# Attention norm from f32 sums over key blocks, one-column products, and scaling in the output's add

## Chip, cores, metric

The kernel runs on all 8 cores of one Trainium2 chip, one batch row of 512 tokens on each core, and nothing is exchanged between cores. The metric is the device time in microseconds of the slowest core. Engines are TensorE (PE; its weight loads are PEld), VectorE (DVE), ScalarE (ACT), GpSimd (POOL) and SyncE (SP), which only issues transfers.

## What is computed

A block of two layers with two mixers and two mixtures of experts. Only the first mixer matters here: attention with squared scores, 8 key heads, 2 query heads for each, head size 128, over 512 tokens of 256 features.

```python
qk = jnp.einsum('bthd,bshd->bhts', q, k) * scale
a = qk ** DEG                                   # DEG = 2
a = jnp.where(causal, a * jnp.exp(gate), 0.0)
norm = jnp.sum(a, axis=-1) + 1e-06
y = jnp.einsum('bhts,bshd->bthd', a, v)
y = y / jnp.transpose(norm, (0, 2, 1))[..., None]
...
return y.reshape(B, T, H * R * D) @ Wc + bc
```

Its output multiplies, after a SiLU, what the first mixture of 32 experts and 2 shared ones gives; the second layer follows (a gated running sum with a convolution, then 16 routed and 4 shared expert pieces).

## The kernel before

All products are made to full f32 precision out of three f32r products: each operand is split into a high part (ScalarE, an activation Copy) and a low part (VectorE or GpSimd, a subtraction), and `product3` (L113) adds high x high, high x low and low x high in PSUM. That rules the work of the other engines: nearly every tile that TensorE reads was written by ScalarE and then by VectorE or GpSimd.

Each engine has its own program, with an order written out by hand; semaphores tie them together. The attention stage is the loop over 8 key heads `h` in each of them (TensorE L804, ScalarE L1050, VectorE L1506, GpSimd L1645), with two query heads `q` inside, so 16 pairs `i = 2h + q`.

- `project` (L534) makes one of q0, k, q1 of a head, six matmuls of 512 columns into one of two banks. `scores` (L547) gives the scores, keys on partitions and queries on columns, in three tiles for a query head: key block 0 (512 columns), key block 1 (384), and the rest (block 2's 256; for q = 0 also block 3 of both query heads). VectorE multiplies each by the decay (`apply_decay`, L1333), ScalarE squares it twice, to `a_hi` and to the f32 tile `att` (`square`, L921), GpSimd subtracts to `a_lo` (`a_low`, L1604).
- `weigh_high` and `weigh_low` (L564, L588) add V times these to y in `acc_ps`, features on partitions, tokens on columns. `norm_high` and `norm_low` (L580, L598) do the same with a block of ones in place of V, four matmuls each of 512, 384, 256 and 128 columns, so that the norm stands on all 128 partitions in `norm_ps`.
- The norm is inverted by ScalarE (`log_norm`, `invert`: Ln, then Exp of its negative), and corrected by one Newton step on VectorE (`newton_a`, `newton_b`, L1343); `divide` (L1355) scales y in PSUM. Only then is y split (`y_high`, `y_low`) and multiplied with Wc.
- `output` (L605) adds the four query heads of two key heads into one bank, 24 matmuls of 256 columns for each half of the tokens; `add_output` (L1365) adds the bank to `mixed` in one instruction of 512 columns. There are 8 of them. The last two stand in `last_output` (L848), between the first expert products.

What sets the order around the change: TensorE's program runs from step to step of these, the first expert products (`z_products`) fill the last head, and `values(1, ...)` (L518), the second half of V, the first. VectorE's steps of the first router (`ROUTE`, L1321) stand one in each of heads 1 to 5. GpSimd also makes the causal masks of the next head's decay (`mask`, L1589) and the low parts of weight pieces (`split_lo`, L1582). SP loads, for each head, the row of gate sums (`load_g`), a weight piece (`load_w`) and the head's rows of Wc (`load_wc`), each after the slot is free. `split_wc` (L1324) splits Wc with both inputs in SBUF.

## Time and profile before

| | |
|---|---|
| time of the runs | median 370.78 us of 3 (370.23 to 371.06) |
| the profiled execution | 370.83 us, span of its slowest core 369.1 us |
| spans of the 8 cores | 366.4 to 369.1 us |
| granted TensorE clock | 0.996 to 0.999 of full |
| busy in the span | PE 355.5 us, PEld 313.7, DVE 251.7, ACT 236.6, POOL 205.2 |
| attention heads | from about 28 to 169 us of the span |

A span runs from a core's first to its last instruction. In a row of the timeline the first number is the start in us from the span's start, the second the length in us; the length of a matmul takes in its way through the array, so that matmuls overlap, and what one costs is the distance to the start of the next (its step). The same holds, by about 0.1 us, for instructions of VectorE. A bracket at the end of a row names the idle time ahead of it and who ended it. `x4` is four merged instructions. An f32 matmul leaves two records.

### The profile page before, as it was taken

Reading aid. Unit: us, or ns where it says so; the run is one execution under the profiler, and the core shown is the slowest. Engines: PE = TensorE matmul, PEld = TensorE weight load, DVE = VectorE, ACT = ScalarE, POOL = GpSimd, SP = SyncE. Lnnn points to the kernel's source line nnn. Section 1 sums busy time; section 2 is a strip of 40 time slices with the busy share of each in tenths; the row PEclk is TensorE's granted clock in tenths of the full one; section 3 lists DMA queues with packets and bytes.
Section 4 is the critical chain, followed back from the end, with each engine's and each line's share of the span. In section 5 each row is a group of like instructions: output and inputs, shape, how many; then the busy total and the mean of one; then the engine's idle time right before and its main releaser. Section 6 shows DMA issues by size and latency. Waiting matters only on the chain.

```text
span 369.1 us, 5888 instructions; the slowest of 8 cores (366.4 to 369.1 us)
## 1 busy us (share of the span) xinstructions
PE 355.5 (96%) x2055; PEld 313.7 (85%) x2055; DVE 251.7 (68%) x464; ACT 236.6 (64%) x440; POOL 205.2 (56%) x187
## 2 busy tenths in 40 slices
PE   7999999999999999999999999999999999999993
PEld 6768888899999999999999889988998768888882
DVE  3494489978697977777675667576557859835443
ACT  2556898888888786747666567564858444645431
POOL 1633757847465666607777788771324555647521
PEclk9999999999999999999999999999999999999998
DMA  6324320311212101183877687964202276565101
GB/s 163 84 106 115 70 75 28 101 71 30 59 30 57 59 0 31 18 216 118 226 203 193 184 194 189 215 165 129 87 1 87 56 260 154 162 141 164 79 0 57
DMA packets 17676, 40.41 MB, mean 109 GB/s; under 512 B 2576, under 2 KB 3568, under 8 KB 17648
## 3 DMA queue, kind: packets, MB, share of 16 engines
q1 hardware_dynamic: 17648, 40.05, 40.6%
q8 instruction: 16, 0.26, 0.3%
q14 instruction: 12, 0.10, 0.1%
HBM read 39.40 MB, written 0.64 MB: 108 GB/s over the span
## 4 chain that ended last, share of the span: by engine, by line
PE 70%; DVE 9%; DMA 7%; ACT 7%; POOL 4%; issue 2%; SPq 1%; DVEq 0%; POOLq 0%; ACTq 0%
PE ring_ps L114 12%; PE ring_ps L115 11%; PE ring_ps L116 11%; PE acc_ps L114 5%; PE acc_ps L116 5%; PE acc_ps L115 5%; DMA w_raw<-in_w_e 3%; PE acc_ps L595 3%; PE one_ps L602 3%; PE acc_ps L578 3%; PE one_ps L586 3%; PE one_ps L114 2%; PE acc_ps L577 2%; PE one_ps L116 2%; PE one_ps L115 2%
## 5 line engine op out<-in xcount | busy, mean ns | idle before, releaser
L1586 POOL TENSOR_TENSOR w_lo<-w_raw,w_hi 128x512 fp32r<-128x512 f32 (+1 forms) x44 | 69.9, 1593 | 40.1 <-ACT w_hi L872 31.3
L114 PE MATMUL ring_ps<-xn_hi,w_hi 128*128 128x512 f32 (+1 forms) x184 | 72.2, 393 | 1.4 <-DVE scratch L1405 0.9
L1607 POOL TENSOR_TENSOR a_lo<-scratch,a_hi 128x512 fp32r<-128x512 f32 (+2 forms) x48 | 55.6, 1178 | 29.2 <-ACT scratch L931 29.2
L115 PE MATMUL ring_ps<-xn_lo,w_hi 128*128 128x512 f32 (+1 forms) x184 | 70.3, 382 | 0.0
L116 PE MATMUL ring_ps<-xn_hi,w_lo 128*128 128x512 f32 (+1 forms) x184 | 70.1, 381 | 0.0
L1618 POOL TENSOR_TENSOR scratch<-scratch 128x512 f32<-128x512 f32 x32 | 44.1, 1379 | 26.2 <-ACT scratch L962 26.1
L872 ACT ACTIVATE w_hi<-w_raw 128x512 fp32r<-128x512 f32 (+1 forms) x58 | 42.1, 729 | 3.7 <-DMA w_raw<-in_w_e 3.3
L114 PEld LDWEIGHTS ring_ps<-xn_hi,w_hi 128*128 128x128 f32 x184 | 34.7, 189 | 7.7 <-DVE scratch L1405 1.3
L116 PEld LDWEIGHTS ring_ps<-xn_hi,w_lo 128*128 128x128 f32 x184 | 34.6, 188 | 7.0
L1341 DVE TENSOR_TENSOR ring_ps<-ring_ps,scratch 128x512 f32<-128x512 f32 (+2 forms) x48 | 28.4, 604 | 17.6 <-PE ring_ps L116 15.0
L115 PEld LDWEIGHTS ring_ps<-xn_lo,w_hi 128*128 128x128 f32 x184 | 34.8, 189 | 4.9 <-issue 0.2
L955 ACT ACTIVATE a_hi<-scratch 128x512 fp32r<-128x512 f32 x20 | 12.7, 633 | 35.6 <-DVE scratch L1405 29.0
L1618 POOL TENSOR_TENSOR scratch<-scratch,v_hi 128x512 f32<-128x512 f32 x15 | 20.2, 1345 | 27.1 <-ACT scratch L979 23.4
L929 ACT ACTIVATE a_hi<-ring_ps 128x512 fp32r<-128x512 f32 (+2 forms) x48 | 25.5, 531 | 7.8 <-DVE ring_ps L1341 7.3
L962 ACT ACTIVATE scratch<-ring_ps 128x512 f32<-128x512 f32 x34 | 20.2, 595 | 14.7 <-PE ring_ps L116 14.7
L1405 DVE TENSOR_TENSOR ring_ps<-scratch,ring_ps 128x512 f32<-128x512 f32 x32 | 22.2, 694 | 9.6 <-POOL scratch L1618 9.4
L114 PE MATMUL acc_ps<-w_hi,a_hi 128*128 128x256 f32 x96 | 27.3, 284 | 0.7 <-DVE a_lo L1378 0.7
L116 PE MATMUL acc_ps<-w_hi,a_lo 128*128 128x256 f32 x96 | 27.2, 283 | 0.0
L115 PE MATMUL acc_ps<-w_lo,a_hi 128*128 128x256 f32 x96 | 27.2, 283 | 0.0
L931 ACT ACTIVATE scratch<-ring_ps 128x512 f32<-128x512 f32 (+2 forms) x48 | 25.7, 535 | 0.0
L1405 DVE TENSOR_TENSOR scratch<-scratch,ring_ps 128x512 f32<-128x512 f32 x15 | 10.3, 685 | 20.6 <-POOL scratch L1618 20.5
L1378 DVE TENSOR_TENSOR a_lo<-ring_ps,a_hi 128x512 fp32r<-128x512 f32 x24 | 16.5, 690 | 9.5 <-ACT a_hi L955 9.0
(274 smaller groups left out, 976.0 us busy)
## 6 DMA issues: line engine op xcount, KB each, us to landing
w_raw<-in_w_e SPq DMA_DIRECT2D x34, 256.0 KB, 4.6
scratch<-gates SPq DMA_DIRECT2D x16, 512.0 KB, 6.2
w_raw<-in_w_e SPq DMA_DIRECT2D x20, 384.0 KB, 3.8
v_hi<-gates SPq DMA_DIRECT2D x8, 512.0 KB, 6.5
w_raw<-in_w_qk SPq DMA_DIRECT2D x8, 384.0 KB, 5.2
wc_raw<-in_w_c SPq DMA_DIRECT2D x8, 256.0 KB, 2.7
scratch<-g_rows SPq DMA_DIRECT2D x7, 256.0 KB, 4.5
w_raw<-in_w_v SPq DMA_DIRECT2D x4, 256.0 KB, 4.2
```

What stands on the lines that cost most here:

```text
L114: pe.matmul(out, w_hi, x_hi, start=first, stop=False)
L115: pe.matmul(out, w_hi, x_lo, start=False, stop=False)
L116: return pe.matmul(out, w_lo, x_hi, start=False, stop=last)
L872: act.activation(w_tile(w_hi, p), w_raw[:, p % RAW_SLOTS, 0:width], ACT.Copy).then_inc(w_hi_ready, 1)
L929: act.activation(a_hi[:, there], score, ACT.Square, scale=DH ** -0.5).then_inc(a_hi_ready, 1)
L931: act.activation(att[:, there], score, ACT.Square, scale=DH ** -0.5).then_inc(squared, 1)
L962: act.activation(e_act[:, e % E_SLOTS], ex0.z_bank(e), ACT.Relu).then_inc(ex0.act_ready, 1)
L1341: dve.tensor_tensor(score, score, decay[:, h % 2, at:at + width], ALU.mult).then_inc(decayed, 1)
L1405: dve.tensor_tensor(h_out, act_in, z_in, ALU.mult).then_inc(ex.h_ready, 1)
L1586: pool.tensor_tensor(w_tile(w_lo, p), w_raw[:, p % RAW_SLOTS, 0:width], w_tile(w_hi, p).bitcast(F32), ALU.subtract).then_inc(w_lo_pool, 1)
L1607: pool.tensor_tensor(a_lo[:, at:at + width], att[:, at:at + width], a_hi[:, at:at + width].bitcast(F32), ALU.subtract).then_inc(a_ready, 1)
L1618: pool.tensor_tensor(act_io, act_io, ex.e_gate[:, r % (2 * ex.pairs)], ALU.mult).then_inc(ex.gated, 1)
```

## The change

The norm is no longer made by ones times a_hi and a_lo. The blocks of `att` (f32) that belong to the same queries are added: VectorE adds key block 1 onto block 0 for queries 128 to 511 (`join`, 384 columns), GpSimd adds block 2 for queries 256 to 511 (`join_third`, 256 columns). TensorE then takes each 128 x 128 block of the sum as stationary operand and multiplies it with one column of ones, plus one such product for key block 3: five plain f32 products with one column, which leave the norm of a token on the token's partition, a 128 x 4 tile (`norm`). VectorE adds 1e-6 and takes the reciprocal (`invert`).

y stays unscaled. It is split as soon as it is summed (a semaphore `weighed`), multiplied with Wc for each query head by itself, 6 matmuls for half of the tokens, and the bank, tokens on partitions, is added to `mixed` with the inverse norm as scalar of each partition (`add_output`, two instructions of 256 columns). There are 32 outputs of one bank each in place of 8. The two Newton steps, the division, ScalarE's Ln and Exp, the constants `ones_r` and `eps_norm` go.

The order within the heads is another on every engine, as the diff shows: the outputs of head h - 1 stand in head h.

```diff
-            def norm_high(h, q):
-                i = h * REP + q
-                after(pe, fixed, 3 * (i - 1) + 2)
-                for j in range(TT):
-                    at, width = A_AT[q][j], width_of(j)
-                    pe.matmul(norm_ps[:, T - width:T], ones_r[:, :], a_hi[:, at:at + width], start=j == 0, stop=False)
...
+            def norm(h, q):
+                i = h * REP + q
+                after(pe, inverted, 2 * i)
+                if i == 0:
+                    pe.wait_ge(g_t_ready, 1)
+                pe.wait_ge(joined_2, i + 1)
+                for t in range(TT):
+                    block = joint[:, q, t * P:(t + 1) * P] if t else att[:, A_AT[q][0]:A_AT[q][0] + P]
+                    mm = pe.matmul(norm_ps[:, t:t + 1], block, ones[:, 0:1], start=True, stop=t < TT - 1)
+                at = A_AT[q][TT - 1]
+                mm = pe.matmul(norm_ps[:, TT - 1:TT], att[:, at:at + P], ones[:, 0:1], start=False, stop=True)
                 mm.then_inc(summed, 1)
...
+            def output(h, q, n, bank=out_ps):
+                i = h * REP + q
+                if h < HKV - 1:
+                    after(pe, out_added, KC * (KC * i + n))
+                else:
+                    pe.wait_ge(out_added, KC * (KC * i + n - (0 if i == QH - REP and not n else 1)))
...
+                pe.wait_ge(wc_ready, h + 1)
+                pe.wait_ge(y_ready, i + 1)
+                there = slice(q * D, (q + 1) * D)
+                for t in (2 * n, 2 * n + 1):
+                    tok = slice(t * P, (t + 1) * P)
+                    mm = product3(pe, bank[:, t % 2 * D:(t % 2 + 1) * D], y_hi[:, i % Y_SLOTS, tok], y_lo[:, i % Y_SLOTS, tok],
+                                  wc_hi[:, h % WC_SLOTS, there], wc_lo[:, h % WC_SLOTS, there], True, True)
+                mm.then_inc(out_ready, 1)
...
             turn_g()
-            project(1, 0)
             for h in range(HKV):
                 last = h == HKV - 1
+                if not last:
+                    project(h + 1, 0)
                 scores(h, 0, 0)
+                if h:
+                    norm(h - 1, 0)
                 scores(h, 0, 1)
                 if h == 0:
                     values(1, [1, 2])
...
+                if h:
+                    output(h - 1, 0, 0)
+                    norm(h - 1, 1)
                 scores(h, 0, 2)
+                if h == 0:
+                    values(1, [3])
+                if h:
+                    weigh_low(h - 1, 1)
...
                     project(h + 1, 1)
-                if h == 0:
-                    values(1, [3])
                 scores(h, 1, 0)
                 weigh_high(h, 0)
+                if h:
+                    output(h - 1, 0, 1)
+                weigh_low(h, 0)
                 scores(h, 1, 1)
-                norm_high(h, 0)
+                scores(h, 1, 2)
+                if h:
+                    output(h - 1, 1, 0)
...
                     project(h + 1, 2)
...
+                weigh_high(h, 1)
+                if h:
+                    output(h - 1, 1, 1)
+            norm(HKV - 1, 0)
             weigh_low(HKV - 1, 1)
+            output(HKV - 1, 0, 0)
+            norm(HKV - 1, 1)
 
             def last_output():
 
+                pe.wait_ge(inverted, 2 * QH)
+                output(HKV - 1, 0, 1, norm_ps)
+                output(HKV - 1, 1, 0)
+                output(HKV - 1, 1, 1, norm_ps)
...
             def y_high(h, q):
                 i = h * REP + q
-                act.wait_ge(fixed, 3 * i + 3)
+                act.wait_ge(weighed, i + 1)
...
+            def join(h, q):
 
                 i = h * REP + q
+                dve.wait_ge(squared, i * NTILE + 2)
+                after(dve, summed, i - REP + 1)
+                first, second = A_AT[q][0] + P, A_AT[q][1]
+                dve.tensor_tensor(joint[:, q, P:T], att[:, first:first + T - P], att[:, second:second + T - P], ALU.add).then_inc(joined_1, 1)
+
+            def invert(h, q):
+
+                i = h * REP + q
+                to = norms[:, i % NORMS]
+                dve.wait_ge(summed, i + 1)
+                after(dve, out_added, 2 * HALVES * (i - NORMS + 1))
+                dve.tensor_scalar(to, norm_ps[:, 0:TT], EPS_NORM, None, ALU.add).then_inc(inverted, 1)
+                dve.wait_ge(inverted, 2 * i + 1)
+                dve.reciprocal(to, to).then_inc(inverted, 1)
...
+            def add_output(h, q, n, bank=out_ps):
...
+                for t in (2 * n, 2 * n + 1):
+                    dve.scalar_tensor_tensor(out=mixed_tok[:, t], in0=bank[:, t % 2 * D:(t % 2 + 1) * D], scalar=norms[:, i % NORMS, t:t + 1],
+                                             in1=mixed_tok[:, t], op0=ALU.mult, op1=ALU.add).then_inc(out_added, 1)
...
             for h in range(HKV):
                 last = h == HKV - 1
-                if h not in EARLY:
-                    apply_decay(h, 0, 0)
+                apply_decay(h, 0, 0)
+                if h:
+                    invert(h - 1, 0)
                 apply_decay(h, 0, 1)
...
+                if h in ROUTE:
+                    ROUTE[h]()
                 apply_decay(h, 0, 2)
...
+                if h:
+                    add_output(h - 1, 0, 0)
+                if last:
+                    copy_gates(0)
+                if h:
+                    invert(h - 1, 1)
+                    y_low(h - 1, 1)
                 apply_decay(h, 1, 0)
...
                     qk_low(h + 1, 0)
                 if h:
+                    add_output(h - 1, 0, 1)
+                split_wc(h)
                 apply_decay(h, 1, 1)
+                apply_decay(h, 1, 2)
+                join(h, 0)
+                if h:
+                    add_output(h - 1, 1, 0)
                 if not last:
                     qk_low(h + 1, 1)
+                    qk_low(h + 1, 2)
+                join(h, 1)
+                y_low(h, 0)
                 if h:
+                    add_output(h - 1, 1, 1)
+            invert(HKV - 1, 0)
+            add_output(HKV - 1, 0, 0)
+            y_low(HKV - 1, 1)
+            invert(HKV - 1, 1)
+            add_output(HKV - 1, 0, 1, norm_ps)
+            experts(ex0, {1: lambda: add_output(HKV - 1, 1, 0), 2: lambda: add_output(HKV - 1, 1, 1, norm_ps)})
...
+            def join_third(h, q):
+                pool.wait_ge(joined_1, h * REP + q + 1)
+                pool.wait_ge(squared, (h * REP + q + 1) * NTILE)
+                at = A_AT[q][2]
+                pool.tensor_tensor(joint[:, q, 2 * P:T], joint[:, q, 2 * P:T], att[:, at:at + 2 * P], ALU.add).then_inc(joined_2, 1)
...
             for h in range(HKV):
-                if h and h < HKV - 1:
-                    mask(h + 1)
                 a_low(h, 0, 0)
                 a_low(h, 0, 1)
                 a_low(h, 0, 2)
                 for p in unit_pieces(h):
                     split_lo(p)
-                if h == 0:
-                    mask(1)
-                for tile in range(NTILE):
-                    a_low(h, 1, tile)
+                a_low(h, 1, 0)
+                join_third(h, 0)
+                if h < HKV - 1:
+                    mask(h + 1)
+                join_third(h, 1)
+                a_low(h, 1, 1)
+                a_low(h, 1, 2)
```

On ScalarE, `split_wc(h)` opens the head and `y_high(h, 0)` closes it, with `y_high(h - 1, 1)` ahead of the square of tile (0, 2); before its first expert activation ScalarE waits until the last norm is summed (`act.wait_ge(summed, QH)`). SP issues `load_wc(h)` ahead of `load_g(h + 2)` and `load_w(8 + h)` instead of behind them, and waits for the last norm's sum, not for its correction, before the experts' weights.

## Rows read from the trace of the kernel before

**Rows 1.** Windows, core 0: busy time of each engine, granted clock, DMA share

```profile
28.00:45.00 17.00, 16.70 (x84) 14.09 (x83) 8.32 (x17) 12.67 (x28) 10.60 (x15) 1.00 0.36 82
92.00:108.00 16.00, 16.00 (x98) 14.57 (x97) 13.01 (x21) 12.85 (x26) 9.95 (x11) 1.00 0.23 47
```

**Rows 2.** Timeline of TensorE, head 3: start us, length us, engine, line, operation

```profile
100.52 0.39 PE L577 MATMUL acc_ps<-a_hi,v_hi 128*128 128x512 f32 x1
...
101.73 0.39 PE L114 MATMUL ring_ps<-qk_hi 128*128 128x384 f32 x1
...
102.30 0.75 PE L586 MATMUL one_ps<-a_hi,ones_r 128*128 128x512 f32 x4
102.89 0.45 PE L114 MATMUL ring_ps<-xn_hi,w_hi 128*128 128x512 f32 x1
...
104.66 0.76 PE L595 MATMUL acc_ps<-a_lo,v_hi 128*128 128x512 f32 x4
105.26 0.45 PE L114 MATMUL ring_ps<-xn_hi,w_hi 128*128 128x512 f32 x1
...
106.70 0.75 PE L602 MATMUL one_ps<-a_lo,ones_r 128*128 128x512 f32 x4
107.28 0.34 PE L114 MATMUL one_ps<-wc_hi,y_hi 128*128 128x256 f32 x1
107.46 0.28 PE L115 MATMUL one_ps<-wc_lo,y_hi 128*128 128x256 f32 x1
107.58 0.28 PE L116 MATMUL one_ps<-wc_hi,y_lo 128*128 128x256 f32 x1
```

**Rows 3.** Timeline of TensorE, the router's f32 products (L513)

```profile
14.17 0.98 PE L513 MATMUL acc_ps<-rw,xn 128*128 128x40 f32 x8
14.98 0.48 PE L114 MATMUL ring_ps<-w_hi,xn_hi 128*128 128x512 f32 x1
15.30 0.39 PE L115 MATMUL ring_ps<-w_lo,xn_hi 128*128 128x512 f32 x1
...
269.79 0.48 PE L513 MATMUL acc_ps<-rw,scratch 128*128 128x16 f32 x3
```

**Rows 4.** Groups by line and form, VectorE and GpSimd: count, busy us, mean ns

```profile
L1348 DVE SCALAR_TENSOR_TENSOR one_ps<-one_ps,scratch 128x512 f32<-128x512 f32 x16 | 11.2, 698 | 5.0 <-ACT scratch L941 4.8
...
L1451 DVE SCALAR_TENSOR_TENSOR scratch<-ring_ps,cols,scratch 128x256 f32<-128x256 f32 x4 | 1.8, 479 | 1.1 <-ACT scratch L1017 1.1
...
L1607 POOL TENSOR_TENSOR a_lo<-scratch,a_hi 128x512 fp32r<-128x512 f32 x24 | 32.5, 1352 | 28.3 <-ACT scratch L931 28.3
...
L1607 POOL TENSOR_TENSOR a_lo<-scratch,a_hi 128x384 fp32r<-128x384 f32 x16 | 18.2, 1136 | 0.0
L1607 POOL TENSOR_TENSOR a_lo<-scratch,a_hi 128x256 fp32r<-128x256 f32 x8 | 5.9, 740 | 0.9 <-ACT scratch L931 0.9
```

**Rows 5.** Timeline of VectorE, head 3

```profile
103.12 0.56 DVE L1341 TENSOR_TENSOR ring_ps<-ring_ps,scratch 128x384 f32<-128x384 f32 x1
103.58 0.68 DVE L1331 TENSOR_TENSOR qk_lo<-ring_ps,qk_hi 128x512 fp32r<-128x512 f32 x1
104.18 1.75 DVE L1326 TENSOR_TENSOR wc_lo<-wc_raw,wc_hi 128x512 fp32r<-128x512 f32 x1
```

**Rows 6.** Timeline of VectorE, a routing step in head 2

```profile
72.98 0.76 DVE L1260 TENSOR_TENSOR rt_pair<-rt_score 128x64 f32<-128x64 f32 x1
...
74.47 0.23 DVE L1262 TENSOR_TENSOR rt_pair<-rt_score 128x32 f32<-128x32 f32 x1
```

**Rows 7.** Timeline of TensorE and VectorE in the first head

```profile
34.30 0.40 PE L114 MATMUL ring_ps<-xn_hi,w_hi 128*128 128x512 f32 x1
...
34.58 0.69 DVE L1241 TENSOR_TENSOR v_lo<-acc_ps,v_hi 128x512 fp32r<-128x512 f32 x1 [1.94 <-ACT v_hi L901]
```

**Rows 8.** Timeline of TensorE, the last output before the experts

```profile
164.04 0.28 PE L116 MATMUL one_ps<-wc_hi,y_lo 128*128 128x256 f32 x1
164.36 0.39 PE L114 MATMUL one_ps<-wc_hi,y_hi 128*128 128x256 f32 x1
```

More of the change, by code:

```diff
@@ L89 @@
 MIX_AT, RESIDUAL_AT = 4, 9
+TURNED_FOR = (REP * (HKV - 2) + 0, 1)
 def in_ring(p):
@@ L458, in _ @@
             load_gates(ex0, 1)
-            sp.wait_ge(fixed, 3 * QH)
+            sp.wait_ge(summed, QH)
             walk_experts(ex0)
@@ L594, in weigh_low @@
                         at, width = A_AT[q][j], width_of(j)
-                        pe.matmul(acc_ps[:, q, T - width:T], v_hi[:, j, h * DH:(h + 1) * DH], a_lo[:, at:at + width],
-                                  start=False, stop=j == TT - 1)
-            def norm_low(h, q):
-                for j in range(TT):
-                    at, width = A_AT[q][j], width_of(j)
-                    mm = pe.matmul(norm_ps[:, T - width:T], ones_r[:, :], a_lo[:, at:at + width], start=False, stop=j == TT - 1)
-                mm.then_inc(summed, 1)
@@ L605, in output @@
-            def output(two, n, heads=range(2 * REP), bank=out_ps):
-                if 0 in heads and bank is out_ps:
-                    after(pe, out_added, two * HALVES + n)
-                if two + n == 0:
+                        mm = pe.matmul(acc_ps[:, q, T - width:T], v_hi[:, j, h * DH:(h + 1) * DH], a_lo[:, at:at + width],
+                                       start=False, stop=j == TT - 1)
+                mm.then_inc(weighed, 1)
+            def norm(h, q):
[9 more added lines that the diff above has]
+                mm = pe.matmul(norm_ps[:, TT - 1:TT], att[:, at:at + P], ones[:, 0:1], start=False, stop=True)
+                mm.then_inc(summed, 1)
@@ L614, in output @@
-                for m in heads:
-                    h, q = 2 * two + m // REP, m % REP
-                    i = h * REP + q
-                    pe.wait_ge(y_ready, i + 1)
-                    there = slice(q * D, (q + 1) * D)
-                    for t in (2 * n, 2 * n + 1):
-                        tok = slice(t * P, (t + 1) * P)
-                        mm = product3(pe, bank[:, t % 2 * D:(t % 2 + 1) * D], y_hi[:, i % Y_SLOTS, tok], y_lo[:, i % Y_SLOTS, tok],
-                                      wc_hi[:, h % WC_SLOTS, there], wc_lo[:, h % WC_SLOTS, there], m == 0 and t % 2 == 0,
-                                      m == 2 * REP - 1 and t % 2 == 1)
@@ L835, in _ @@
                     project(h + 1, 2)
-                scores(h, 1, 2)
-                weigh_low(h, 0)
-                if h + 2 < HKV:
-                    project(h + 2, 0)
-                norm_low(h, 0)
-                if h >= 2:
-                    output(h // 2 - 1, h % 2)
-            weigh_high(HKV - 1, 1)
-            norm_high(HKV - 1, 1)
+                weigh_high(h, 1)
+                if h:
+                    output(h - 1, 1, 1)
+            norm(HKV - 1, 0)
             weigh_low(HKV - 1, 1)
-            norm_low(HKV - 1, 1)
+            output(HKV - 1, 0, 0)
+            norm(HKV - 1, 1)
             def last_output():
-                for heads in ([0, 1], [2], [3]):
-                    for n in range(HALVES):
-                        if n == 1 and 0 in heads:
-                            pe.wait_ge(fixed, 3 * (QH - 1) + 2)
-                        output(HKV // 2 - 1, n, heads, norm_ps if n else out_ps)
+                pe.wait_ge(inverted, 2 * QH)
+                output(HKV - 1, 0, 1, norm_ps)
+                output(HKV - 1, 1, 0)
+                output(HKV - 1, 1, 1, norm_ps)
             experts0(2, last_output)
@@ L1051, in _ @@
                 last = h == HKV - 1
+                split_wc(h)
                 if h and not last:
                     decays(h + 1)
-                if h and h not in EARLY:
-                    y_high(h - 1, 0)
                 square(h, 0, 0)
-                if h in EARLY:
-                    y_high(h - 1, 0)
+                for p in unit_pieces(h) if h else ():
+                    split_hi(p)
                 square(h, 0, 1)
@@ L1061, in _ @@
                     v_high(1, [1, 2])
-                else:
-                    log_norm(h - 1, 1)
-                    invert(h - 1, 1)
-                for p in unit_pieces(h):
-                    split_hi(p)
-                square(h, 0, 2)
+                    split_hi(unit_pieces(h)[0])
                 if not last:
                     qk_high(h + 1, 0)
+                if h:
+                    y_high(h - 1, 1)
+                square(h, 0, 2)
                 if h == 0:
@@ L1631, in _ @@
             pool.memset(upto[:, :], 1.0).then_inc(const_filled, 1)
-            for tile, value in ((eps_ln[:, :], EPS_LN), (eps_norm[:, :], EPS_NORM), (ones[:, :], 1.0),
-                                (ones_r[:, :].bitcast(F32), 1.0)):
+            for tile, value in ((eps_ln[:, :], EPS_LN), (ones[:, :], 1.0)):
                 pool.memset(tile, value).then_inc(const_ready, 1)
```

135 lines of the change are left out of this document (33 added, 102 removed).

## The prediction, made before the changed kernel ran

> **What bounds the kernel now.** I read the windows first, to see which engine fills each stretch; then TensorE's timeline of one head, for the price of each of its groups; then VectorE's and GpSimd's rows, for the work that is moved to them. In the windows [rows 1] TensorE is busy 16.70 of 17 us in the stretch that holds the first head and 16.00 of 16 in a middle one, at a granted clock of 1.00, while VectorE is at 13.01, ScalarE at 12.85 and GpSimd at 9.95 of 16. So the attention stage is TensorE's own work, back to back. Every microsecond taken off TensorE there is won, if nobody makes it wait; every wait that is added is paid in full.
>
> **What TensorE loses and gains in work.** In one head's timeline [rows 2] `norm_high(h, 0)` takes 102.30 to 102.89, 0.59 us, and `norm_low` 106.70 to 107.28, 0.58; each ends on a narrow matmul, after which the next step is about 0.05 longer (107.28 to 107.46 is 0.18, where the same step takes 0.12 at 107.46 to 107.58). That is 0.63 for each, and there are 2 for each of 16 query heads (groups of four, as the rows have them). Removed: 32 x 0.635 = 20.3 us.
> Added: 16 times five one-column products with a plain f32 stationary block. The nearest rows are the router's [rows 3]: 8 records, which are four products, take 14.17 to 14.98, so 0.101 us a record and 0.20 a product with 40 columns; the 16-column ones step by the same 0.1 (three in 0.48; if one is some 0.27 long, as the eight in 0.98 show, that leaves two steps of 0.1). So the price doesn't hang on the columns, and I take it for one column too. The matmul behind the group steps 0.32 instead of 0.23, so 0.09 more. A norm costs 10 x 0.101 + 0.09 = 1.10; 16 make 17.6. Bounds: 0.06 a record, half of a 256-column step, gives 11; 0.11 gives 19. I keep 0.101, of the nearest row. The net is only **-2.7 us**: the norm's work hardly becomes smaller on TensorE.
> The Trainium skill speaks against the change here (TensorE: Matmul & The Clock Gate, LDWEIGHTS and Weight-path perf modes): a weight load takes its columns / 1.2 ns, and the fast form isn't there for FP32. By that a norm is 10 x 107 ns and the saving would be 1.8 us, an estimate; the router's rows agree to 6%.
> The output products are the same 192 matmuls, six to a group at 0.12: 0.72 a group.
>
> **VectorE, ScalarE, GpSimd.** Three passes of 0.70 us [rows 4] for each of 16 query heads go (two Newton steps and the division), and eight 512-wide adds. In come 64 scaled adds of 256 columns. The row of that form with a column of scalars is 0.479 long [rows 4]; since an instruction starts some 0.08 to 0.10 before the last one ends (128x384 is 0.56 long and steps 0.46 [rows 5]), one costs 0.40 and `add_output` 0.80. A join of 384 columns costs 0.46, an inversion (two tiny chained ones) about 0.4, an estimate from the 0.23 of a 32-column one [rows 6]. Sums for a head: off 4.2 + 0.6 (a 512-wide step, 103.58 to 104.18); on 4 x 0.80 + 2 x 0.46 + 2 x 0.4 = 4.9. VectorE's total stays, so no engine becomes the bound by sum. ScalarE loses Ln and Exp, which nobody else waits for any more. GpSimd gets 2 x 0.74 us a head (its 256-column row [rows 4]) of 16.5 and has room. Constants and semaphore names cost nothing: they lie ahead of the tokens' arrival.
>
> **Where TensorE would wait.** I lay the new order out with these prices, and 0.2 us from the end of a group's issue to VectorE's start: a 256-column matmul is 0.28 long and steps 0.12, which leaves 0.16, and a little for the semaphore.
> (a) *First head.* `values(1, [3])` is moved ahead of `project(1, 1)`. It needs `v_low(1, [1])`, which starts at 34.58 and lasts 0.69 [rows 7], so ends at 35.27, but TensorE would issue it at 34.30: a stall of 1.0 us with its restart. `scores(0, 1, 2)` then waits 0.2 for ScalarE's square of (1,0), which nothing covers since `norm_high` is gone. The old order lost 0.3 in this head. **+0.9.** Bounds 0.7 and 1.2.
> (b) *Heads 1 to 6.* A single output bank is written and emptied four times a head. Between `output(h-1, 0, 1)` and `output(h-1, 1, 1)` TensorE has weigh_low 0.60, two score groups and a projection 0.57 + 1.77, an output 0.72, weigh_high 1.21 [rows 2]: 4.87 us. In that time VectorE must start (0.2), add (0.80), split Wc, apply two decays (0.47 + 0.33), join (0.46), add (0.80, and 0.08 until its semaphore): 3.14 plus the split. The split of Wc is 1.75 long in this head [rows 5], 1.66 as a step: 4.80. So it just holds, with 0.07 to spare. Bounds a head: 0 when the split takes the 0.6 of its neighbours of the same width, 0.8 when the join also meets GpSimd. The split could also be 1.95, when a 512-wide GpSimd instruction of 1.35 [rows 4] has just begun ahead of its own 0.6; between these I take 0.1 for each of six heads: **+0.6.**
> (c) *Routing steps* now stand between the decays of tiles (0,1) and (0,2), where VectorE is free for 2.0 us, but where GpSimd works without a pause on `a_low`. In [rows 6] a 64-column TENSOR_TENSOR with both inputs in SBUF takes 0.76 and a 32-column one 0.23: the first one stood still while GpSimd's instruction ran. The steps of heads 2, 4 and 5 have two to four such instructions; each can lose up to one GpSimd instruction, 0.74 to 1.35 [rows 4]. In my layout GpSimd's chain of `a_low` runs for another 2.7 us once the step begins, and head 2's four such instructions pass one at a time between its instructions; with 0.7 for the rest it takes 3.4, less the 2.0 of room and 0.8 of idle time behind `qk_low`: 0.6 us late. Heads 4 and 5 have less to do: 0.2 each. **+1.0.** Bounds 0 and 1.5.
> By the Trainium skill (SBUF — State Buffer, Who interferes with whom) a VectorE instruction with two SBUF inputs and a GpSimd one that reads SBUF exclude each other, and the later one blocks fully until the other ends. The row agrees. If that rule always met a fresh `a_low`, (b) would be 0.3 a head and the sum 1.2 us higher, an estimate.
> (d) *Last head and end.* There is no projection to fill the head's start, so `output(6, 0, 0)` and `norm(6, 1)` wait 0.2 for VectorE. After `output(6, 1, 1)` comes norm(7,0), 1.1; weigh_low(7,1) then needs GpSimd's join_third and two a_low: 0.74 + 1.14 + 0.74 [rows 4] after a join that ends 0.4 before that output does, so 2.3 us behind it, where TensorE stands at tile 2 at 1.5: 0.8, with the restart 0.9. `output(7, 1, 1)` needs its bank emptied after `output(7, 0, 1)`: 0.2 + 0.8 + 0.1 against 0.72, 0.35. The first expert product behind it needs a weight piece split on VectorE, after the first expert's product: 0.6 + 0.7 against 0.72, 0.55. Together 2.0; the old order lost 0.3 there (a step of 0.32 where 0.12 is usual, and a slow restart) [rows 8]. **+1.7.** Bounds 0.4 and 2.2.
> Behind the stage nothing changes: the experts' rate is set by TensorE, and their loads are released by its progress, so they move with it. SP now asks for Wc ahead of the gate row; Wc is free (its split is done in the head before), so nothing queues behind it.
>
> **The sum**, against the profiled execution (370.83 us, span 369.1; the median of the runs shown is 370.78, so the two are one): 370.8 - 2.7 + 0.9 + 0.6 + 1.0 + 1.7 = **372.3 us**.
>
> **Rivals.**
> *R1, the cover holds (faster).* Heads 1 to 6 and the end stay fed. Place: GpSimd's queue. If it is done with `a_low(7, 1, 2)` within 1.5 us of `output(6, 1, 1)` the end costs 0.4, and if its instructions leave VectorE's two-input ones alone (b) and (c) are 0: 370.8 - 2.7 + 0.9 + 0.4 = 369.4. For it: 0.07 of slack is still slack, and GpSimd is idle for 6 of 16 us. It decides at 0.8 us: if GpSimd comes that much earlier. Chance 0.22.
> *R2, no difference.* Heads hold, the end and the first head cost what they must: 370.8 - 2.7 + 0.9 + 1.7 + 0.3 (what is left of (b) and (c)) = 371.0. Chance 0.23.
> *R3, VectorE's chain becomes the period.* The join meets GpSimd as the Wc split does (0.46 becomes 1.2): 0.7 a head over six heads instead of 0.1, so 372.3 + 3.6 = 375.9. It starts to cost once the join takes over 0.53. Against it: GpSimd waits for that very join, so it's mostly idle then. Chance 0.14.
> *R4, the one-column products are cheaper than the router's*, 0.06 a record: 6.5 us less, 365.8. Against it: 40 and 16 columns cost the same. Chance 0.05.
> *Forecast as summed*, 371.6 to 373.6: 0.36.
>
> **Chances.** The bound of 0.2% (0.74 us), about what a measurement of this kernel can tell from no change, puts 370.0 to 371.5 in the middle. Faster: R1 and R4, 0.27. Same: R2, 0.23. Slower: the forecast and R3, 0.50. The likeliest case's own range is 371.6 to 373.6; to hold 8 in 10 it must take in R1 and most of R3: 369.0 to 376.0; R4 and the far end of R3 and R1 are left out.
>
> **What would show it.** Norm groups of ten records in 1.0 us; if they take 0.6, R4. In the middle window TensorE idle by 0.1 to 0.3 us a head, released by VectorE's scaled add (waits on `out_added`) or, in heads 2, 4 and 5, by late squares; none at all speaks for R1 or R2, 0.7 a head for R3. A gap of 1.0 us before `values(1, [3])` near 34.3. After the last head, gaps on GpSimd's a_low, on the adds and on VectorE's w_lo, 1.9 in all. A middle head that is 0.34 us shorter than now means that the saving is as priced. I'd be wrong at the root if a stretch behind the attention changes its length.

## The result, and the profile after

The changed kernel takes 375.62 us, the median of 4 runs (374.79 to 376.99), beside 370.5 us of the kernel before in the same session: a ratio of 1.014, 95% interval 1.0104 to 1.0177. It is slower, by 5.1 us. The forecast was 372.3 us in a range of 369.0 to 376.0: the direction holds and the time lies in the range, but most of the 5 us comes from two things that the sum doesn't contain, so that the time lies in the range by luck. Of two kernels below (`e2_wide32`, `e12_one_column`) disturbed executions left only two runs, so their profiles are compared and no ratio is given.

The profiled execution of the changed kernel took 376.99 us. The first view is the cores' (span, mean granted clock of TensorE); every core of the kernel before stood at 0.996 to 0.999.

```profile
core 0: 371.7 us, clock 0.985
core 1: 367.6 us, clock 0.987
...
core 6: 375.1 us, clock 0.974
core 7: 371.6 us, clock 0.986
```

The clock is down on all eight cores, and the spans lie 7.5 us apart instead of 2.7. The windows of core 6, the slowest, show where (columns as in [rows 1]):

```profile
28.00:45.00 17.00, 16.07 (x82) 13.49 (x82) 9.99 (x16) 12.42 (x28) 10.90 (x16) 1.00 0.48 96
45.00:62.00 17.00, 15.30 (x88) 14.03 (x87) 10.22 (x23) 10.44 (x22) 8.70 (x9) 0.80 0.31 75
62.00:78.00 16.00, 16.00 (x106) 14.84 (x105) 14.27 (x29) 10.45 (x22) 10.51 (x12) 1.00 0.20 45
78.00:94.00 16.00, 16.00 (x96) 14.75 (x95) 11.62 (x38) 10.17 (x21) 10.88 (x13) 0.89 0.20 56
...
86.00:87.00 1.00, 1.00 (x5) 0.96 (x5) 0.06 (x1) 0.07 (x1) 0.73 (x1) 0.50 0.56 219
```

TensorE is as busy as before (16.00 of 16 us) and yet does less: 96 matmuls in 78 to 94 us where the stretch before it has 106. The granted clock there is 0.89, and the last row, one microsecond out of it, shows 0.50: the lower of the two clocks, 1.2 instead of 2.4 GHz. So a fall is short and complete. 16 x (1 - 0.89) is 1.8 us lost; added up in windows of 1 us, each fall lasts 3.4 us and costs 1.70 or 1.71. In the attention stage the eight cores have 24 (3, 2, 3, 4, 2, 2, 5, 3); the kernel before has none there. TensorE's timeline around that fall:

```profile
82.87 0.36 PE L602 MATMUL one_ps<-ones,scratch 128*128 128x1 f32 x2
83.09 0.42 PE L113 MATMUL ring_ps<-qk_hi 128*128 128x384 f32 x1
...
84.41 0.95 PE L600 MATMUL one_ps<-ones,scratch 128*128 128x1 f32 x8
85.22 0.36 PE L602 MATMUL one_ps<-ones,scratch 128*128 128x1 f32 x2
85.44 0.36 PE L113 MATMUL ring_ps<-qk_hi 128*128 128x256 f32 x1
85.64 0.33 PE L114 MATMUL ring_ps<-qk_lo,qk_hi 128*128 128x256 f32 x1
85.78 0.41 PE L115 MATMUL ring_ps<-qk_hi,qk_lo 128*128 128x256 f32 x1
85.99 0.41 PE L113 MATMUL ring_ps<-qk_hi 128*128 128x256 f32 x1
...
89.08 0.43 PE L113 MATMUL ring_ps<-xn_hi,w_hi 128*128 128x512 f32 x1
89.35 0.39 PE L114 MATMUL ring_ps<-xn_lo,w_hi 128*128 128x512 f32 x1
89.58 0.39 PE L115 MATMUL ring_ps<-xn_hi,w_lo 128*128 128x512 f32 x1
```

The reader should see three things. TensorE doesn't stand still: each start is inside or at the end of the one before. Steps of 256 columns go from 0.12 to 0.21 us behind 85.6, and those of 512 are back at 0.23 at 89.35. And the fall comes right behind a group of ten one-column records (84.41 to 85.44, 1.03 us), with its sister group ending 1.3 us ahead of it.

The second thing that no term had is in head 1. ScalarE's timeline, core 6 (in brackets the idle time ahead and its releaser), then SP's queue, then TensorE's waits in 28 to 178 us:

```profile
42.30 0.63 ACT L936 ACTIVATE y_hi<-acc_ps 128x512 fp32r<-128x512 f32 x1
46.59 0.63 ACT L875 ACTIVATE wc_hi<-wc_raw 128x512 fp32r<-128x512 f32 x1 [3.66 <-DMA wc_raw<-in_w_c]
47.13 1.90 ACT L908 ACTIVATE scratch<-scratch,neg_g 128x512 f32<-128x512 f32 x4
48.94 0.57 ACT L926 ACTIVATE a_hi<-ring_ps 128x512 fp32r<-128x512 f32 x1
49.42 0.58 ACT L929 ACTIVATE scratch<-ring_ps 128x512 f32<-128x512 f32 x1
```

```profile
38.13 0.33 SPq L398 DMA_DIRECT2D scratch<-g_rows  x1
38.50 0.43 SPq L387 DMA_DIRECT2D w_raw<-in_w_qk  x1
39.58 0.33 SPq L391 DMA_DIRECT2D wc_raw<-in_w_c  x1
```

```profile
PE ring_ps L113 <- ACT scratch L929: 1.7, 1, 1.7
PE ring_ps L113 <- DVE w_lo L1109: 1.0, 1, 1.0
PE acc_ps L113 <- issue: 0.9, 1, 0.9
PE one_ps L113 <- DVE xn L1354: 0.3, 1, 0.3
PE ring_ps L113 <- DVE qk_lo L1309: 0.2, 1, 0.2
```

The new order puts ScalarE's `split_wc(h)` first in each head. In head 1 the transfer of Wc(1) isn't there: it was issued at 39.58, behind a gate row and a projection weight, and took 7.0 us to land where the median of the eight is 2.6. ScalarE stands 3.66 us, the decays and squares queue behind it, and TensorE waits 1.7 us for the square (0, 0, 0.6, 0.8, 1.5, 1.7 and 2.0 on the others). On all cores this happens once. The other rows stand where gaps were expected: 0.9 at `values(1, [3])`, which meets the `v_lo` of [rows 7], and at the end 1.0 on the weight's split and 0.3 on the scaled add, where before there was a step of 0.32 [rows 8]. In the six heads between there is nothing.

For the comparisons that follow I take the **attention stage** from TensorE's timeline: from the transposing product L633 to the first matmul of an expert's output. In core 6 after the change:

```profile
25.41 0.33 PE L633 MATMUL one_ps<-ident,scratch 128*128 128x128 f32 x1 [0.50 <-DVE neg_g L1209]
...
177.17 0.28 PE L113 MATMUL acc_ps<-w_hi,a_hi 128*128 128x256 f32 x1
```

151.76 us. As a mean over the eight cores it is 143.24 before (142.96 to 143.93) and 148.25 after (145.39 to 151.76): +5.0, where the mean span grew by 4.1. Before, two cores also wait for ScalarE's square (0.8 and 0.4 us); the best core takes 142.96. What comes ahead of the stage is 25.8 in both; what comes behind is 198.6 before and 197.7 after, and 197.5 to 198.2 in most kernels below. I did not follow that part up; it is no loss. The slowest core sets the time, so the spread counts too.

### The profile page after: what moved, and what is told of

The parts are those of the page before. It is cut to its first block, busy times and chain, and to the rows that moved or that the text cites. A ratio compares the mean times of both kernels' runs of the same rounds, so it can differ in the third digit from the quotient of the medians.

```text
span 375.1 us, 6111 instructions; the slowest of 8 cores (367.6 to 375.1 us)
## 1 busy us (share of the span) xinstructions
PE 359.2 (96%) x2087; PEld 317.6 (85%) x2087; DVE 255.9 (68%) x520; ACT 219.1 (58%) x408; POOL 215.2 (57%) x201
## 4 chain that ended last, share of the span: by engine, by line
PE 74%; DVE 11%; DMA 5%; ACT 5%; issue 2%; POOL 2%; SPq 1%; DVEq 0%; ACTq 0%; POOLq 0%
PE ring_ps L113 13%; PE ring_ps L114 12%; PE ring_ps L115 12%; PE acc_ps L113 6%; PE acc_ps L115 6%; PE acc_ps L114 6%; PE one_ps L600 3%; PE acc_ps L587 3%; PE acc_ps L578 2%; PE one_ps L113 2%; DMA wc_raw<-in_w_c 2%; PE acc_ps L577 2%; DMA v_hi<-gates 2%; PE one_ps L115 2%; PE one_ps L114 2%
## 5 line engine op out<-in xcount | busy, mean ns | idle before, releaser
L113 PE MATMUL ring_ps<-xn_hi,w_hi 128*128 128x512 f32 (+1 forms) x184 | 73.5, 399 | 2.2 <-DVE scratch L1387 1.0
L1584 POOL TENSOR_TENSOR a_lo<-scratch,a_hi 128x512 fp32r<-128x512 f32 (+2 forms) x48 | 53.9, 1132 | 36.9 <-ACT scratch L929 36.9
L114 PE MATMUL ring_ps<-xn_lo,w_hi 128*128 128x512 f32 (+1 forms) x184 | 71.6, 389 | 0.0
L115 PE MATMUL ring_ps<-xn_hi,w_lo 128*128 128x512 f32 (+1 forms) x184 | 70.9, 385 | 0.0
L113 PEld LDWEIGHTS ring_ps<-xn_hi,w_hi 128*128 128x128 f32 x184 | 35.9, 195 | 8.7 <-DVE scratch L1387 1.4
L114 PEld LDWEIGHTS ring_ps<-xn_lo,w_hi 128*128 128x128 f32 x184 | 35.6, 193 | 5.1 <-issue 0.2
L1354 DVE SCALAR_TENSOR_TENSOR xn<-one_ps,norms,xn 128x256 f32<-128x256 f32 x64 | 27.7, 473 | 6.7 <-PE one_ps L115 6.4
```

The source lines that it names most:

```text
L113: pe.matmul(out, w_hi, x_hi, start=first, stop=False)
L114: pe.matmul(out, w_hi, x_lo, start=False, stop=False)
L115: return pe.matmul(out, w_lo, x_hi, start=False, stop=last)
L1354: dve.scalar_tensor_tensor(out=mixed_tok[:, t], in0=bank[:, t % 2 * D:(t % 2 + 1) * D], scalar=norms[:, i % NORMS, t:t + 1], in1=mixed_tok ...
L1584: pool.tensor_tensor(a_lo[:, at:at + width], att[:, at:at + width], a_hi[:, at:at + width].bitcast(F32), ALU.subtract).then_inc(a_ready, 1)
```

## The experiments

Theory A: the falls come from what the norm's products give TensorE to do, one column each. B: from plain f32 products or their weight loads as such. C: from TensorE's waits. Four variants of the changed kernel were run together.

**Width.** The five products of a norm move 128 columns of ones, or 32, in place of one; their count, stationary blocks and order stay. The inversion reads every 128th column.

```
-    mm = pe.matmul(norm_ps[:, t:t + 1], block, ones[:, 0:1], ...)
+    mm = pe.matmul(norm_ps[:, t * P:t * P + 128], block, ones[:, 0:128], ...)
```

> The norm's products move 128 columns of ones instead of one (same stationary blocks, same number of products and weight loads); the inversion reads every 128th column. Theory A (the clock falls because of what the one-column products leave TensorE to do): the granted clock is 1.00 on all cores in all of the attention stage, a norm group costs at most 0.1 us more, and the time falls by about three dips of 1.7 us on the slowest core, to 368 to 371 us. Theory B (plain f32 products and their weight loads as such pull the clock down): the dips stay, 375 us or more. Theory C (TensorE's waits in the first head and at the end do it): the dips stay too.

> 32 columns instead of one. Theory A: fewer dips than the 24 that the eight cores of the changed kernel's profile show in the attention stage, or as many if 32 columns are still too few to matter; a norm group costs the same 1.00 us. Theory B and C: about 24 dips, 375 us.

Measured with 128 columns: 372.35 us, ratio 1.005 (1.0027 to 1.0073), one fall in the attention stage (core 1, 51 to 55 us) instead of 24, stage 145.02. A expected 368 to 371 us; the waits that stay are in the difference. With 32: 371.3 and 372.2, one fall (core 2, same place), stage 144.14. B falls: the same 160 weight loads and records are there. The group of ten records takes 1.03 us from its start to the next matmul with one column or 32, and 1.03 to 1.04 with 128, so more columns are almost free. Both kernels still wait 0 to 2.0 us on ScalarE's square, and their one fall is right at that wait. The edit also puts the five results 128 columns apart in the bank, where they stood side by side; that was not tried by itself.

**Spacing.** `norm(h - 1, 1)` moves behind `weigh_low(h - 1, 1)`, which keeps the two groups of a head further apart.

```
                 if h:
                     output(h - 1, 0, 0)
-                    norm(h - 1, 1)
                 scores(h, 0, 2)
...
                     weigh_low(h - 1, 1)
+                    norm(h - 1, 1)
```

> One column as in the changed kernel, but the norm of the second query head stands behind weigh_low instead of ahead of scores tile (0,2): 2.6 us between the two norm groups instead of 1.2. Theory A: fewer dips, 369 to 373 us. Theory B: as many, since as many f32 products run: 375 us. The inversion comes 1.3 us later; VectorE may be late by that, so up to 0.3 us a head on top.

Measured: 377.18 us, 1.0176 (1.0152 to 1.0201). Nothing falls in heads 2 to 6 any more, where the changed kernel has 13 falls, but head 1 has two or three falls in a row on seven of the eight cores (19 between 48 and 61 us), and two follow in the last head. Here TensorE's waits on ScalarE in head 1 were up to 3.0 us. The 369 to 373 us of theory A are missed by 4. So the distance matters, and the width isn't all: a long wait beside the groups brings falls as well.

**The first head.** With 128 columns, and `values(1, [3])` back behind `project(1, 1)`.

```
                 scores(h, 0, 2)
-                if h == 0:
-                    values(1, [3])
...
                     project(h + 1, 1)
+                if h == 0:
+                    values(1, [3])
```

> As the kernel with 128 columns, and in the first head values(1, [3]) stands behind project(1, 1) again, as before the change. If the 0.9 us gap of the first head is priced right, it is gone and the time is 0.9 us less than with 128 columns alone; if something else of the first head is late next, 0 to 0.5 less.

Measured: 372.4 us, 1.005 (1.0032 to 1.0068), the same as without the move; the stage is 144.23 against 145.02. The gap of 0.9 is gone, and a wait of 1.2 us on ScalarE's square stands some 6 us later in the same head.

Now theory W: the wait for Wc(1) is a loss of its own, and the cause of head 1's falls. Its edit, on ScalarE:

```
-                split_wc(h)
+                if h != 1:
+                    split_wc(h)
...
                 square(h, 0, 2)
+                if h == 1:
+                    split_wc(h)
```

> The changed kernel (one column) with one move: ScalarE's split of Wc(1) stands behind the squares of head 1's third tile and no longer at the head's start, where ScalarE was seen to stand 2 to 4 us for Wc's transfer, and TensorE up to 2.0 us for the square behind it. Theory W (that wait is a stall of its own, and TensorE's idle time beside two norm groups is what brings the clock falls of that head): the wait on ScalarE's square near 48 to 51 us is 0 on all cores, the 6 or 7 of 24 clock falls that lie between 45 and 60 us go, those of the later heads stay; mean span 2.0 to 2.5 us lower, time about 373. Rival V (the norm groups alone bring the falls, and the wait is covered elsewhere): the falls of that head stay, time 375 to 376.

Measured: 373.22 us, 1.0066 (1.0035 to 1.0097). No wait on the square and no fall between 45 and 62 us on any core; 14 falls stay, all from 65 us on. On core 2, the one with none, the stage is 142.85 us. W holds, and the number is what the change is worth in the stage without Wc and the clock: 0.4 us less than the mean of before, 143.24, but only 0.1 less than its best core, 142.96, which is as undisturbed as this one.

Then both together, 32 columns and the later split:

> 32 columns of ones in the norm products and the later split of Wc(1) together. Theory W: clock at 1.00 in the whole attention stage, TensorE's wait on ScalarE's square (0 to 1.4 us in the run with 32 columns, mean 0.8) gone: attention stage (from the first decay product to the first expert output product) about 143.3 us against 144.1 with 32 columns alone and 143.2 before; time about 370.3, no difference from before. Rival V: 371.3, as with 32 columns alone.

Measured: 370.59 us, 0.9997 (0.9977 to 1.0017), no fall in the stage, and 142.91 to 142.98 us on every core. Rival V would have had 371.3. Width and the later split together give back all that was lost. This kernel and `e5_wc_later` differ in the columns alone and ran on one chip, and the pair doesn't rest on one profiled execution: a core's mean granted clock lies below 0.995 in 34 of 40 cases (five executions) with one column, and in none of 72 (nine) with 32.

**Two more stalls.** Besides these two edits, `values(1, [3])` behind the projection as above, and VectorE splits the next weight piece ahead of its add of output(7,0,1):

```
+            split_lo(PIECE["e0", 0] + AHEAD_W)
             add_output(HKV - 1, 0, 1, norm_ps)
             experts(ex0, ...)
```

`experts` itself no longer splits that piece.

> As the kernel before in this list (32 columns, Wc(1) split later), and two more moves: in the first head values(1,[3]) stands behind project(1,1) again (stall 0.9), and VectorE splits the first expert stage's next weight piece ahead of its add of output(7,0,1) instead of behind the first expert's product (stall 1.0 with all cores at full clock). Theory: each stall ahead of a TensorE that is busy throughout is paid in full and so is won back: 370.3 - 0.9 - 0.9 = 368.5, faster than before by 0.5%. Rival: the first is given back by a wait on ScalarE's squares (as the run that moved it alone suggests: it gained 0 to 0.8), and the second by the wait for the output bank: 369.8 to 370.3.

Measured: 369.48 us, 0.9973 (0.9952 to 0.9994): 0.3% faster than before, the best kernel here. The stage takes 141.67 to 141.72 us. 1.25 of the 1.8 arrive. The waits of core 4 in 28 to 178 us:

```profile
PE ring_ps L113 <- ACT scratch L929: 1.2, 1, 1.2
PE one_ps L113 <- DVE xn L1357: 0.3, 1, 0.3
```

The 1.0 at the end is won in full. The 0.9 of the first head is mostly given back as the wait of 1.2, as the rival had it.

**The price of a norm product.** Three of the five one-column products of each norm are left out.

> The changed kernel with three of the five one-column products of every norm left out (the norms of the first three token blocks are not computed, the last block's is used for all four), so 48 of 80 products less. Theory (a norm product is paid on TensorE at 0.20 us, and the narrow products bring the clock falls): 48 x 0.20 = 9.7 us less in the attention stage, and the falls of heads 2 to 7 nearly all gone, together 12 to 14 us: 361 to 364. Rival (TensorE only waits elsewhere instead): less than 5 us.

Measured: 370.54 us, 1.0013 (0.9987 to 1.0038), and a stage of 139.08 us in the mean, 9.2 less than the changed kernel's. TensorE's timeline, core 1:

```profile
76.00 0.28 PE L600 MATMUL one_ps<-ones,scratch 128*128 128x1 f32 x2
76.14 0.36 PE L602 MATMUL one_ps<-ones,scratch 128*128 128x1 f32 x2
76.36 0.43 PE L113 MATMUL ring_ps<-qk_hi 128*128 128x384 f32 x1
```

0.36 us for the first group of a head instead of 1.03: 0.22 a product left out, 10.7 us over 16 groups. No fall is left in heads 2 to 7; head 1 keeps 7 on six cores, at the Wc wait. Part of the 10.7 isn't won: a head's period goes from 16.6 us to 15.4 to 15.8 where 15.2 was due, and TensorE now waits for GpSimd's `a_low` and longer for ScalarE. Both theories missed the time. It is 370.5 though the stage is 4.2 us shorter than before and the mean span 4.3, since the cores' spans now lie 10 us apart (358.4 to 368.5) and the slowest one counts. That core, 5, isn't slow in the stage (138.70) but behind it: 204.2 us, where the others take 196.6 to 199.3. TensorE waits there for a product of VectorE, which waits for GpSimd and that for a transfer, and a fall follows at 301 us:

```profile
297.89 1.26 POOL L1601 TENSOR_TENSOR scratch<-scratch,v_hi 128x512 f32<-128x512 f32 x1 [5.58 <-DMA v_hi<-gates]
300.00 0.50 PE L113 MATMUL ring_ps<-xn_hi,w_hi 128*128 128x512 f32 x1 [2.71 <-DVE scratch L1387]
```

Why that transfer came late was not followed up.

**ScalarE's decays.** To get rid of the 1.2 us, `decays(1)` (1.9 us ahead of the squares of head 0) moves behind head 0's last `y_high` in the kernel `e7_all`. The second kernel is the same with one column.

```
                 if h == 0:
                     v_high(1, [3])
-                    decays(1)
...
                 y_high(h, 0)
+                if h == 0:
+                    decays(1)
```

> The kernel with all four moves so far (32 columns, Wc(1) split later, values(1,[3]) behind project(1,1), VectorE's early weight split), and ScalarE's decays(1), 1.93 us ahead of the squares of head 0's second query head, moved behind head 0's last y_high. Theory: these 1.9 us of ScalarE are the whole of TensorE's one wait of 1.1 to 1.2 us near 38 to 39 us that took back the gain of the values' move, and in their new place they are covered, since TensorE reaches the third score group of head 1 only 5 us later: attention stage 141.7 - 1.1 = 140.6 us, time 368.4. Rival: the decays of head 1 then come late (after the masks near 45.5 us), and the same 1 us is lost in head 1: 141.7, time 369.5.

> The same kernel with the products of one column as in the change, that is, without the 32 columns and with all else equal. Theory A (the columns alone decide on the clock falls): one to three falls of TensorE's clock on most cores, of 1.7 us each, from the second head on, time 2 to 4 us above the kernel with 32 columns. Rival C (TensorE's waits bring the falls; with all long waits gone there are none): the same time within 0.5 us, with 0.1 us less for the narrower products.

Measured, on a chip where the kernel before takes 371.7: 378.64 us, 1.0174 (1.0148 to 1.0201), and 379.76, 1.0216 (1.0191 to 1.0241). The theory is wrong by 9 us, the slower chip allowed for. ScalarE, core 0:

```profile
43.12 1.96 ACT L908 ACTIVATE scratch<-scratch,neg_g 128x512 f32<-128x512 f32 x4
52.17 1.92 ACT L908 ACTIVATE scratch<-scratch,neg_g 128x512 f32<-128x512 f32 x4 [7.09 <-DMA scratch<-g_rows]
```

The gate row has one buffer, and `decays(1)` releases the load of the next row. Head 1 begins with `decays(2)`, which wants that row at once; it lands 7 us later. TensorE waits 4.5 to 6.5 us for the square of head 1, and 18 falls follow there, now with 32 columns too. It is the Wc story once more: an in-order engine asks at a head's start for a transfer that has only just been released. In heads 2 to 7 the kernel with one column has 9 falls and the one with 32 has none, on one chip; the times differ by 1.1 us and not by the 2 to 4 expected. The stall beside them blurs that comparison, so it was made again without it.

> The moves of the kernel that was 0.3% faster (32 columns, Wc(1) split later, values(1,[3]) behind project(1,1), VectorE's early weight split), with ScalarE's decays(1) at head 0's end as in the run that lost 8 us, and now also decays(h+1) of heads 1 to 6 behind the head's fourth square instead of at the head's start. Theory: those 8 us were ScalarE standing 7.1 us for the gate row of head 2, whose load is released by decays(1), with the squares of head 1 queued behind it; with the row wanted 8 us later into the head it has landed, the wait of 4.5 to 6.5 us and the 18 clock falls of head 1 go, and the attention stage takes 140.6 us against 141.7: 0.8% faster than the kernel before. Rival: 1.9 us of decays in the middle of a head make the squares behind them late in every head, so that 0.3 us or more a head are lost: 143 us, no gain over the kernel before.

The edit: `decays(h + 1)` of heads 1 to 6 behind `square(h, 1, 0)`. Measured: 371.32 us, 1.0014 (0.9994 to 1.0035). On three cores the stage takes 141.3 us, 0.4 less than the 141.7 of `e7_all`; on the other five 142.9 to 144.9, in the mean 142.8. On core 5 ScalarE stands at head 2's start:

```profile
64.89 0.63 ACT L875 ACTIVATE wc_hi<-wc_raw 128x512 fp32r<-128x512 f32 x1 [6.21 <-DMA wc_raw<-in_w_c]
```

SP asks for Wc(2) only behind the gate row of head 3, which waits for the decays that were moved. So the knot moved on by one head. The gate row's stall itself went, as the theory said; the gain didn't come.

> The kernel that was 0.3% faster (32 columns, Wc(1) split later, values(1,[3]) behind project(1,1), VectorE's early weight split) with the norm's products one column wide again, and nothing else changed. Theory A (the columns decide on the clock falls): on most cores one to three falls of 1.7 us from the second head on, none in the kernel with 32 columns; mean span 2 to 4 us higher, time about 1% above it. Rival C (the waits of TensorE bring the falls): none of them, the same time within 0.5 us.

This is `e7_all` with the products one column wide again and nothing else changed. Measured: 371.2 and 372.8 us. TensorE's waits are the same row for row; the falls are 8 on six cores, against none. The windows of core 4 in two stretches, first with one column, then with 32:

```profile
130.00:136.00 6.00, 6.00 (x32) 5.47 (x31) 2.78 (x7) 4.10 (x10) 2.66 (x3) 0.72 0.00 1
146.00:154.00 8.00, 8.00 (x45) 7.38 (x45) 3.75 (x12) 3.94 (x8) 4.56 (x5) 0.79 0.00 0
```

```profile
130.00:136.00 6.00, 6.00 (x41) 5.49 (x39) 3.34 (x9) 4.94 (x11) 3.19 (x3) 1.00 0.00 1
146.00:154.00 8.00, 8.00 (x55) 7.39 (x54) 4.38 (x12) 4.50 (x10) 5.49 (x5) 1.00 0.03 8
```

TensorE is busy in all of both stretches, in both kernels, and finishes 77 matmuls in one and 96 in the other. The stage's mean is 143.18 against 141.69 us; the two cores without a fall take 141.6. That settles A against C for the heads behind the first two (the two profiles are from two chips, but `e9_decays_later` and `e10_one_column` on one chip agree, and so does `e6_wide32_wc` against `e5_wc_later`): with equal order, waits and count of records, the columns decide. The size was smaller than expected: the mean span differs by 1.7 us, not by 2 to 4.

## Why the prediction was right and wrong

**What bounds the kernel** was right: TensorE without a pause, so each gap and each slower step is paid. But the sum took its clock as given. The windows of before show 1.00 [rows 1], and I priced every added matmul by its duration at full clock and never asked whether the new mixture would keep that clock. This is the step that failed ("TensorE's own work, back to back", each record at the router's 0.101 us and the rest at their old steps), and it is most of the result: 24 falls of 1.7 us, 5.1 us a core in the mean, up to 8.5 on core 6. It could have been a rival. The added rows were the narrowest in the kernel, twice ten records with 1.3 us of other work between, in a stretch with no such rows before. By the Trainium skill (TensorE: Matmul & The Clock Gate, Part 1: The HAM clock gate) the array's clock is halved or full by how busy the array has recently been; the rows agree with two levels (0.50 and 1.00) and add that an engine which the busy rows show at 100% can be clocked down.

**The norm's work, -2.7.** Right within 0.3. A group takes 1.03 us, and the step behind it is 0.26 where 0.17 is usual: 1.12 against 1.10. A middle head's period is 16.55 to 16.60 us against 16.89: -0.3, where -0.34 stood. R4, a cheaper record, is out, by the timeline and by the kernel with two products of five.

**(a) First head, +0.9.** The gap at `values(1, [3])` is 0.9, as priced. What I didn't see is that it shields ScalarE: without it TensorE waits 1.2 us for a square. Undoing the move wins 0.2 to 0.8 in the stage.

**(b) Output bank, +0.6, and (c) routing steps, +1.0.** Neither came; in no core does TensorE wait on a scaled add in heads 1 to 6. VectorE's rows, core 1, in head 2 (beside [rows 5, 6]):

```profile
64.09 1.21 DVE L1238 TENSOR_TENSOR rt_pair<-rt_score 128x64 f32<-128x64 f32 x1
...
65.60 0.94 DVE L1240 TENSOR_TENSOR rt_pair<-rt_score 128x32 f32<-128x32 f32 x1
66.58 0.23 DVE L1241 TENSOR_TENSOR rt_pair<-rt_score 128x32 f32<-128x32 f32 x1
...
71.66 1.10 DVE L1304 TENSOR_TENSOR wc_lo<-wc_raw,wc_hi 128x512 fp32r<-128x512 f32 x1
```

The routing step is held up by GpSimd as described (1.21 and 0.94 instead of 0.23) and is 3.1 us long, and the queue behind it absorbs it. The split of Wc is 1.10 long in its new place, not 1.75, so the chain I had at 0.07 of slack has some 0.7. The step that failed in (b) is that a blocked instruction's length was carried to a place where its blocker isn't.

**(d) Last head and end, +1.7.** By steps, on core 6, the add costs 0.5 (the step from 173.21 to 173.74 and a slow restart; 0.35 was priced) and the weight's split 1.2 (174.44 to 175.68; 0.55 was priced); `weigh_low(7, 1)` takes 1.15 us instead of 0.76 [rows 2 have the usual one], 0.4 and not 0.9. That is 2.1, less the 0.3 of the old order: 1.8 net, the parts being off both ways.

**SP's queue, at nothing.** "Wc is free (its split is done in the head before), so nothing queues behind it" was the other failed step. I looked at SP's queue and at when the buffer is free, not at who waits for the transfer: ScalarE, which was moved from a head's middle to its start. That costs 1.0 us of TensorE's wait in the mean (0 to 2.0) and brings head 1's seven falls.

The sum without these two: -2.7 + 0.9 + 1.7 = -0.1, measured -0.1 against the best core of before (142.85 and 142.96) and -0.4 against the mean (143.24). With them: 142.85 + 5.1 + 1.0 = 149.0, measured 148.25; part of a fall overlaps with a wait, which makes the sum too high. So the forecast's +1.5 came from 1.6 us of stalls that weren't there, and R2 ("heads hold, the end and the first head cost what they must", 371.0) describes the kernel that would have been, with a clock at 1.00. `e6_wide32_wc` is nearly that kernel, and takes 370.59. That 375.6 still lies under the range's end is luck: the end stood there for R3, VectorE's join as the period, and in no core of the changed kernel does TensorE wait for the scaled add in those heads.

The prediction also named a sign of being wrong at the root, a stretch behind the attention that changes its length. It became 0.9 us shorter in the mean of the eight cores (198.6 to 197.7, where single cores take 196.6 to 199.4). Whether the change did that is open.

## What to carry to other kernels

When an added operation gives TensorE little to do (one column behind a full weight load), its own duration isn't its price: look whether it stays at full clock, in the windows of every core, and if not, give the same product more columns. 32 cost 0.1 us over the whole stage here and took away 1.5 to 2.2 us a core (143.18 to 141.69, 145.17 to 142.94).

When a wait for a transfer is moved earlier in an in-order queue, look up when that transfer is released and how long it takes in company, not when it lands today; and name what is queued behind the waiting instruction. The same knot cost 1 us with Wc, 8 us with the gate row and came back with the next Wc.

## What the runs showed of the hardware

- A TensorE that is 100% busy can fall to half clock. In the stage behind head 1 there are 17 falls over eight cores with one-column products (14, 9 and 8 in three other orders of the same work, 2 with the groups further apart), and none in six kernels with 32 or 128 columns (`e1_wide128`, `e2_wide32`, `e4_values_last`, `e6_wide32_wc`, `e7_all`, `e9_decays_later`). A seventh, `e11_decays_mid`, has one, right behind a wait.
- A fall costs 1.7 us by the windows. In the stage's length it costs 1.3 to 1.6 where it is the only one on its core (144.18 against 142.85, 143.18 against 141.6), since some waits shrink.
- Which head falls differs from core to core, with the same instructions and nearly the same times; on one core two falls in a row lie 17, 34, 51 or 65 us apart, one to four heads. What picks the head was not settled.
- A wait of 1.3 us or more beside norm groups of 32 or 128 columns brought a fall on three of the cores that had one (1.3, 2.0 and 1.9 us, in `e2_wide32`, `e1_wide128` and `e4_values_last`) and not on others with 1.3 to 1.9; in `e11_decays_mid` one of 1.8 us did at head 2; waits of 4.5 to 6.5 us brought two or three on every core.
